# Lists of a four-layer graph network: which list is placed first, where their records are scattered, where spare rows are zeroed, and how semaphores are set between stages

**Trace summary.** The page is one execution under the profiler, slowest core; times in us unless marked ns, Lnnn a source line. Parts: engine busy times, 40 slices in busy tenths (PEclk is TensorE's granted clock), DMA queues, the critical chain, the costliest instruction groups (busy, mean ns, idle before and its releaser), DMA issues. The chain is left out here.

```text
span 6878.6 us, 95652 instructions
## 1 busy us (share of the span) xinstructions
PE 5189.3 (75%) x22373; PEld 3835.9 (56%) x22373; DVE 3880.8 (56%) x14558; ACT 2789.8 (41%) x8564; POOL 3802.8 (55%) x3879
## 2 busy tenths in 40 slices
PE   2658856997886257875898688727689988899798
PEld 1346644665665146663666466515346655799576
DVE  8757763334666620015887688761347753799522
ACT  0136553223444111114877478611321133799421
POOL 3777765773775267724776477577047730477100
PEclk9878867997887579997999899858779997555699
DMA  2024331112334255543445244400034430000000
GB/s 106 22 61 106 106 72 55 59 56 59 105 106 80 80 118 144 138 142 89 106 104 91 77 105 105 78 11 14 15 94 132 131 63 4 7 8 8 18 12 19
DMA packets 329804, 499.82 MB, mean 73 GB/s; under 512 B 113600, under 2 KB 235147, under 8 KB 328716
## 3 DMA queue, kind: packets, MB, share of 16 engines
q0 software_dynamic: 161536, 325.25, 19.9%
q1 hardware_dynamic: 159036, 154.93, 8.1%
q10 hardware_dynamic: 8784, 14.76, 0.6%
HBM read 423.03 MB, written 71.62 MB: 72 GB/s over the span
## 5 line engine op out<-in xcount | busy, mean ns | idle before, releaser
L957 PE MATMUL e_psO<-e_ROWS,e_S 128*128 128x257 f32 (+3 forms) x4080 | 1263.8, 437 | 5.7 <-DVE e_ROWS L1039 5.1
L862 POOL DMA_INDIRECT e_ROWS<-table,src_other x840 | 823.0, 980 | 370.8 <-issue 238.6
L862 POOL DMA_INDIRECT e_ROWS<-table,dst_other x880 | 848.3, 964 | 281.3 <-issue 227.0
L957 PEld LDWEIGHTS e_psO<-e_ROWS,e_S 128*128 128x128 f32 x4080 | 826.7, 235 | 77.5 <-DVE e_ROWS L1039 7.7
L914 ACT ACTIVATE e_VAL<-e_S,e_FAR 128x128 f32<-128x128 f32 x2160 | 696.2, 390 | 242.2 <-DVE e_FAR L1116 225.7
L988 PE MATMUL e_psS<-ident,e_S 128*128 128x128 f32 x2040 | 509.9, 339 | 197.0 <-DVE e_S L1128 192.3
L2325 POOL DMA_INDIRECT e_ROWS<-table,src_other x420 | 400.9, 955 | 351.2 <-POOLq L83 223.5
L1626 PE MATMUL m_psA<-XT,m_W 128*128 x1440 | 408.7, 441 | 210.1 <-DMA m_W<-in_fw 142.4
L872 ACT ACTIVATE e_ST<-e_psS 128x256 f32<-128x256 f32 x1020 | 388.7, 381 | 391.7 <-PE e_psS L988 389.8
L988 PEld LDWEIGHTS e_psS<-ident,e_S 128*128 128x128 f32 x2040 | 280.7, 168 | 433.2 <-DVE e_S L1128 386.2
L1689 DVE SCALAR_TENSOR_TENSOR X<-m_psB,gates,X 128x256 f32 x275 | 133.1, 484 | 682.4 <-PE m_psB L1650 668.0
(11 more groups left out here) (484 smaller groups left out, 10743.5 us busy)
## 6 DMA issues: line engine op xcount, KB each, us to landing
m_W<-in_mW SPq DMA_DIRECT2D x64, 1024.0 KB, 9.9
e_ROWS<-table,src_other POOLq DMA_INDIRECT x1260
e_ROWS<-table,dst_other POOLq DMA_INDIRECT x880
src_table<-os_fill ACTq DMA_DIRECT2D x20, 672.0 KB
e_FE<-src_table SPq DMA_DIRECT2D x210, 64.0 KB, 2.1
m_job_rec<-in_attr POOLq DMA_DIRECT2D x20, 512.0 KB
rows<-pt_zeros SPq DMA_DIRECT2D x4, 2048.0 KB
m_XR<-rows SPq DMA_DIRECT2D x32, 256.0 KB
```

Of the source, the lines that this page charges most:

```text
L862: pool.indirect_dma_start(out=ROWS[:, v, i, :], out_offset=None, in_=table, in_offset=bass.IndirectOffsetOnAxis(ap=other[:, c:c + 1], axis ...
L957: ins = pe.matmul(psO[:, v % 2, i % each, 0:tw], S[:, v, i, :], ROWS[:, v, i, :], start=(shared or i == 0), stop=(shared or i == G - 1))
```

**Old kernel.**

- median of 3 runs: 6874.62 us (6871.37 to 6895.58)
- the profiled execution: 6880.44 us, span 6878.6 us
- mean granted TensorE clock: 0.823
- TensorE matmul busy: 5189.3 us (75%)
- VectorE busy: 3880.8 us (56%)
- GpSimd busy: 3802.8 us (55%)
- ScalarE busy: 2789.8 us (41%)

**Computes.**

```python
for layer in range(4):
    # graph part: for each edge a weight, then a sum over the edges of a node
    #   layers 0 and 1: weights from src and dst rows, summed by src
    #   layer 2 (two rounds): softmax over the edges of a dst node, summed by dst
    #   layer 3: msg = x_j[dst] * (edge_attr_64 @ G.T), summed by src; then three residual blocks
    ...
    # feed-forward part
    #   layer 0: 6 experts, two per token     layer 1: 8 experts of 256x1024x256, two per token
    #   layer 2: one network for the best half of the tokens
    #   layer 3: a second graph (32768 router edges) scores 4 experts
    ...
def _L1_ffn_ref(x, Wr, br, ln_g, ln_b, W1, b1, W2, b2):
    probs = softmax(x @ Wr + br); top_p, top_idx = top_k(probs, 2)
    h = gelu(einsum('end,edh->enh', xe, W1) + b1)
    y = einsum('enh,ehd->end', h, W2) + b2
    return (weights[:, :, None] * sel).sum(axis=1)
```

**Change tried.**

- `place_edges` for the destination list (391 columns) moves to the second stage of all, with the `Spread` matrix products and the job of source words in it; the router list (256 columns) moves to layer 1, beside the sending of token rows. The source words that GpSimd scatters in the second stage are 124 columns (88 before), and in `t0` 114 (131 before, as 97 columns there went to `Spread`, now 78).
- Destination records go out in `f0`, `k1`, `c1`, `m1` (36, 26, 6, 323 columns); attributes in `t2`, `f2`, `k3`, `k5`, `m5`, `t6` (52, 34, 44, 38, 152, 71); router records in `m3`, `r6`, `o6` (66, 130, 60). `p5` has no job (96 columns before).
- The zero rows of `rows3` are written in `f2` and no longer in `pt3`.
- A stage's semaphores are cleared at the start of the following stage, whose own are others, and are set to one by five engines in turn.

```diff
     def block(self):
-        for sem in self.sems:
-            if not any(sem is z for z in self.from_zero):
-                self.nc.gpsimd.sem_inc(sem, 1)
-        self.nc.all_engine_barrier()
+        nc = self.nc
+        if Stage.ended:
+            nc.clear_and_free_semaphores(Stage.ended)
+        Stage.ended = self.sems
+        engines = (nc.vector, nc.scalar, nc.sync, nc.gpsimd, nc.tensor)
+        set_to_one = [sem for sem in self.sems if not any(sem is z for z in self.from_zero)]
+        for n, sem in enumerate(set_to_one):
+            engines[n % len(engines)].sem_inc(sem, 1)
+        nc.all_engine_barrier()
...
 def finish_attention
+        if clear is not None:
+            @block.sync
+            def _(sp):
+                sp.wait_ge(order, 1 + 1)
+                per_part = clear.shape[0] // P - 1
+                by_part = clear[0:per_part * P, :].rearrange("(p c) d -> p c d", p=P)
+                starts = range(0, per_part, TG)
+                for c in starts:
+                    w = min(TG, per_part - c)
+                    sp.dma_start(by_part[:, c:c + w, :], zeros[:, 0:w, :]).then_inc(cleared, 16)
+                sp.wait_ge(cleared, 1 + 16 * len(starts))
...
 def place_tokens
-            pool.memset(zeros[:], 0.0).then_inc(zeroed, 1)
...
-            for q in range(parts):
-                sp.dma_start(by_part[:, q * w:(q + 1) * w, :], zeros[:]).then_inc(cleared, 16)
-            sp.wait_ge(cleared, 1 + 16 * parts)
...
 def atom_tables, residual_blocks, project_out
+        @block.gpsimd
+        def _(pool):
+            for scatter in scatters:
+                scatter.run(pool)
...
 def program
-                place_edges(nc, k, "or", a["rdst"], a["rsrc"], rtable, r_row[:], r_rec[:], r_tile[:],
-                            r_hot[:], r_edges, jobs=[by_pool(2)], begins=r_begins[:], spread=by_pe(0))
+                place_edges(nc, k, "od", a["dst"], a["src"], dst_table, dst_row[:], dst_rec[:], by_dst[2][:],
+                            by_dst[3][:], edges, jobs=[by_pool(2)], begins=dst_begins[:], spread=by_pe(0))
...
-                place_edges(nc, k, "od", a["dst"], a["src"], dst_table, dst_row[:], dst_rec[:], by_dst[2][:],
-                            by_dst[3][:], edges, jobs=[(Send, XR[:], to[:], rows3)], begins=dst_begins[:])
+                place_edges(nc, k, "or", a["rdst"], a["rsrc"], rtable, r_row[:], r_rec[:], r_tile[:],
+                            r_hot[:], r_edges, jobs=[(Send, XR[:], to[:], rows3)], begins=r_begins[:])
             expert_groups(nc, k, "m3", rows3, results3, expert_of[:], a["mW1"], a["mb1"], a["mW2"], a["mb2"],
-                          a["affine"], ACT.Gelu, jobs=[(Scatter, dst_row[:], dst_rec[:], dst_table, edges, 0, m)])
+                          a["affine"], ACT.Gelu, jobs=r_part(0))
```

More of the change, by code:

```diff
@@ L44 @@
 CODE = 2 * P
-IN_TABLE = 97
-IN_ROUTER = 88
+IN_TABLE = 78
+IN_LIST = 124
 F32 = mybir.dt.float32
@@ L57 @@
 class Stage:
+    ended = []
     def __init__(self, nc, ctx, tag):
@@ L91, in stage @@
         yield st
-    nc.clear_and_free_semaphores(st.sems)
 def need(eng, sem, it, back, per=1):
@@ L1176, in _, with finish_attention @@
                     dve.wait_ge(gathered[v][i], 16 * n_loop)
-def finish_attention(nc, k, tag, acc, na, hd, elus, guard, jobs=()):
+def finish_attention(nc, k, tag, acc, na, hd, elus, guard, jobs=(), clear=None):
     f1 = hd + 1
@@ L1190, in finish_attention @@
         scatters = [kind(st, f"job{n}", *job) for n, (kind, *job) in enumerate(jobs)]
+        cleared = st.sem("cleared")
         block = st.block()
+        if clear is not None:
[9 more added lines that the diff above has]
+                sp.wait_ge(cleared, 1 + 16 * len(starts))
         @block.gpsimd
@@ L1701, in place_tokens @@
     n_groups = expert_of.shape[1]
-    per_part = rows.shape[0] // P - 1
-    parts = 4
     with stage(nc, tag) as st:
@@ L1724, in place_tokens @@
         spare = st.sb("spare", [P, 1])
-        zeros = st.sb("zeros", [P, per_part // parts, D])
         psum = st.ps("psum", [P, 2, 512])
-        order, summed, iota_made, zeroed, cleared, ranked = (
-            st.sem(s) for s in ("order", "summed", "iota_made", "zeroed", "cleared", "ranked"))
+        order, summed, iota_made, ranked = (st.sem(s) for s in ("order", "summed", "iota_made", "ranked"))
         block = st.block()
@@ L2170, in dve_last, with atom_tables @@
         return dve.scalar_tensor_tensor(out=dst, in0=src, scalar=0.0, in1=ex, op0=ALU.max, op1=ALU.add)
-def atom_tables(nc, k, tag, w, b, table, acc):
+def atom_tables(nc, k, tag, w, b, table, acc, jobs=()):
     kc = D // P
@@ L2191, in atom_tables @@
             st.sem(s) for s in ("w_in", "turned", "turned_out", "made", "pre_out", "ready", "stored", "own"))
+        scatters = [kind(st, f"job{n}", *job) for n, (kind, *job) in enumerate(jobs)]
         block = st.block()
+        @block.gpsimd
+        def _(pool):
+            for scatter in scatters:
+                scatter.run(pool)
         @block.sync
@@ L2424, in _, with residual_blocks @@
                     dve.wait_ge(gathered[v][i], 16 * n_loop)
-def residual_blocks(nc, k, tag, acc, VT, r1, b1, r2, b2):
+def residual_blocks(nc, k, tag, acc, VT, r1, b1, r2, b2, jobs=()):
     kc = D // P
@@ L2550, in _, with project_out @@
             dve.wait_ge(updated, 1 + nb * NTG * kc)
-def project_out(nc, k, tag, VT, w, b):
+def project_out(nc, k, tag, VT, w, b, jobs=()):
     kc = D // P
@@ L2681, in program @@
 def program(nc, a, out):
+    Stage.ended = []
     with ExitStack() as ctx:
@@ L2717, in program @@
         r_rec = late.enter_context(nc.sbuf_tensor("r_rec", [rb, rm, 2], I32))
-        till_e4 = ExitStack()
-        src_row = till_e4.enter_context(nc.sbuf_tensor("src_row", [pb, m], I32))
+        dst_row = late.enter_context(nc.sbuf_tensor("dst_row", [pb, m], I32))
+        dst_rec = late.enter_context(nc.sbuf_tensor("dst_rec", [pb, m, 2], I32))
+        src_row = late.enter_context(nc.sbuf_tensor("src_row", [pb, m], I32))
         table0 = nc.dram_tensor("table0", (NP, 260), F32, kind="Internal").ap()
@@ L2729, in program @@
                 summed = front.enter_context(nc.psum_tensor("src_sum", [P, 512], F32))[:, 0:s_cols]
-                cuts = [0, 3 * NT, 3 * NT + IN_TABLE, 3 * NT + IN_TABLE + IN_ROUTER, m]
+                cuts = [0, 3 * NT, 3 * NT + IN_TABLE, 3 * NT + IN_TABLE + IN_LIST, m]
                 def by_pe(n):
@@ L2749, in program, with d_part @@
             edge_pass(nc, k, "e0", table0, *S, near[:], acc[:], guard=True)
[L2750 to L2755, removed]
+            d_cuts = [0, 36, 62, 68, m]
+            def d_part(n):
+                return [(Scatter, dst_row[:], dst_rec[:], dst_table, edges, d_cuts[n], d_cuts[n + 1])]
+            finish_attention(nc, k, "f0", acc[:], 4, 64, 2, True, jobs=d_part(0))
         with (nc.sbuf_tensor("XT1", [P, D // P, NP], F32) as XT, nc.sbuf_tensor("logits1", [P, NT, 6], F32) as lg,
               nc.sbuf_tensor("gates1", [P, 6, NT], F32) as gates):
-            tokens(nc, k, "k1", XT[:], lg[:], a["rw2"], a["rb2"], hidden=(a["rw1"], a["rb1"]), jobs=s_part(1))
-            choose(nc, k, "c1", lg[:], gates[:], probs=True, renorm=False, jobs=s_part(2))
+            tokens(nc, k, "k1", XT[:], lg[:], a["rw2"], a["rb2"], hidden=(a["rw1"], a["rb1"]), jobs=d_part(1))
+            choose(nc, k, "c1", lg[:], gates[:], probs=True, renorm=False, jobs=d_part(2))
             feed_forward(nc, k, "m1", XT[:], a["ew1"], a["eb1"], a["ew3"], a["eb3"], gates[:], ACT.Relu,
[L2762 to L2769, removed]
+                         mid=(a["ew2"], a["eb2"]), jobs=d_part(3))
         ne = a["mW1"].shape[0]
@@ L2773, in program, with s_part, r_part @@
         rows3 = nc.dram_tensor("rows3", (n_groups * SG + P, D), F32, kind="Internal").ap()
+        s_cuts = [0, 52, 86, 130, 168, 320, m]
+        def s_part(n):
+            return [(StreamScatter, src_row[:], a["attr"], src_table, edges, s_cuts[n], s_cuts[n + 1])]
+        r_cuts = [0, 66, 196, rm]
+        def r_part(n):
+            return [(Scatter, r_row[:], r_rec[:], rtable, r_edges, r_cuts[n], r_cuts[n + 1])]
+        with nc.sbuf_tensor("acc2", [P, NT, 258], F32) as acc, nc.sbuf_tensor("near2", [P, NT, 2], F32) as near:
+            table = nc.dram_tensor("table2", (NP, 258), F32, kind="Internal").ap()
+            make_table(nc, k, "t2", a["W1"], a["a1f"], a["a1n"], table, near[:], bias=a["b1"], jobs=s_part(0))
+            edge_pass(nc, k, "e2", table, *S, near[:], acc[:])
+            finish_attention(nc, k, "f2", acc[:], 2, 128, 1, False, jobs=s_part(1), clear=rows3)
         results3 = nc.dram_tensor("results3", (n_groups * SG, D), F32, kind="Internal").ap()
@@ L2776, in program @@
               nc.sbuf_tensor("weight3", [P, 2, NT], F32) as weight,
-              nc.sbuf_tensor("dst_row", [pb, m], I32) as dst_row, nc.sbuf_tensor("dst_rec", [pb, m, 2], I32) as dst_rec,
```

(20 more changed lines are left out.)

**After the run.** Change in run time: -0.99%.

| | before | after |
|---|---|---|
| median | 6872.99 us (4 runs, 6858.18 to 6895.58) | 6807.17 us (4 runs, 6802.95 to 6810.45) |
| ratio | | 0.9901, 95% interval 0.9873 to 0.9929 |
| span of the profiled execution | 6878.6 us | 6808.6 us |
| mean granted TensorE clock | 0.823 | 0.825 |
| TensorE, VectorE, ScalarE, GpSimd busy | 5189.3, 3880.8, 2789.8, 3802.8 us | 5141.3, 3867.1, 2786.5, 3857.3 us |

The change makes the kernel faster by 66 us, 1.0%. The busy times hardly move; the work is the same and waits less.

A forecast was written before the change was run, and what follows sets the result against it. Stages between barriers each count by their own end, m3 being the largest term; -83 - 37 - 10 + 36 - 22 - 14 + 25 = -105 us gives about 6770 us, range 6700 to 6840.

The forecast's parts named there:

- The expert stage: In m3, 325 fewer scatter columns free 413 us of slowed work, 1,440 matmuls at 4.4 per us taking 330 us: minus 83 us.
- The supposition that TensorE waits for weights: In m3, TensorE was supposed to wait for weights that share the DMA engines with the scatters; part of the minus 83 us.
- Semaphores: At stage starts, about 0.08 us each for some 580 over 40 stages; one engine in five leaves minus 37 us.
- The second stage: GpSimd's 124 columns at about 1.35 us, where 88 took 134 us, end it after some 170 us: plus 36 us.
- `t0`, where GpSimd sends the rest of the source words: The stage t0 follows GpSimd's 131 columns; 17 fewer give minus 22 us.
- Placing the shorter list later: Placing the shorter router list later gives minus 14 us.
- Zero rows out of `pt3`: After pt3, the next stage starts behind the zero stores, at 2359.9 with VectorE done at 2348.6: minus 10 us.
- the other stages that receive scatters: The other stages given scatter columns look long enough to hold them; plus 25 us allowed for contention and overhang.
- The prediction's way to the other side: t2, f2, k3, t6, r6, o6 slow by a fifth, plus 100 us, overhang 40, m3 stays weight-bound: near 6930 us; slower: chance 0.03.

The follow-up runs named there:

- e4: Not a run but a stage of the kernel, a pass over the edges; its first round took 585.5 us before the change and 580.1 us after.

**Why the prediction came out as it did.**

It forecast minus 105 us, to 6770 us; measured were minus 66 us, to 6807 us, within the range. The main cause was named rightly: destination records no longer pass through the expert stage `m3` while that stage loads 2 MB of weights per group. `m3` fell from 618.9 to 518.1 us. With all 391 columns put back there, and 66 router columns moved to `p5`, it took 651.1 us, and the whole kernel was 0.5% slower than the one before. The total came as near as it did in part by luck: stages that receive scatters cost 45 us more than was allowed for them, semaphores and the second stage 15 us more each, while `m3` gained 18 us more than forecast and stages that were not counted some 30 us.

**The expert stage: forecast minus 83 us, measured minus 101.** The rate with destination records and without was read rightly, 3.5 and 4.4 matmuls per us. The term was too small because it counted only the 325 columns by which the scattering shrinks, as if the 66 router columns that remain cost as much as destination columns. They cost nothing that shows: in the 60 us in which 48 of them go out TensorE ran 260 matmuls, and 261 in the kernel that sent destination records of 64 a column there; beside full destination columns it ran 205. With all 391 columns the forecast's own sum gives 497 us of slowed work, some 1,733 matmuls, which at 4.4 per us take 394 us: minus 103 us. The supposition that TensorE waits for weights was half right. The wait that ends last is for token rows and their 2 KB of scale factors, 106 of 400 us; these stand in the queue behind the weights, and a weight block landed after 10.4 us and not 5.9.

**What in the scatters does it is open.** It isn't GpSimd's issuing: with 391 indirect DMAs of 16 or of 64 destination records `m3` took 517.7 and 517.2 us, as if there were none. Nor is it the amount of data, as the scatter queue fills 2.0% of the DMA engines' time. With 128 destination records it took 619 to 664 us, and with these 128 records sent to neighbouring rows 607. But number and rate alone don't decide it either: router records go out 128 at a time each 1.26 us too, and the loads don't slow. It shows as some packets of the loads that take far longer (one in twenty over 480 ns, median 159 ns either way). The Trainium skill, in DMA: Bandwidth & Descriptors, section Queues, rings and completion order, says that a DMA engine takes turns between the queues that have work for it, a whole packet at a time. By that rule the scatters cost the loads turns; but the traces have 32 scatter packets for each indirect DMA with 16, 64 and 128 records and with router records alike, and the loads suffer only beside 128 destination records, so turns alone are not it. What is left is where the records go: the edges are sorted by `dst`, so a column's destination records lie close together (on 47 stretches of 512 bytes, router records on 115). That is a guess that fits the runs; none tests it alone.

**Semaphores: forecast minus 37 us, measured minus 22 in the gaps between stages (63.9 to 41.5 us).** With this part alone on the kernel before the gaps fell to 43.1 us. The price of one was right, 78 ns of GpSimd in the trace; their number was not, 501 and not some 580. Missed was also that the clearing of the ended stage's semaphores and two barriers stay on GpSimd, and that with alternating sets the cleared ones no longer lie in one range: stages with few semaphores start later, not earlier (`c3` 1.05 us and not 0.96), and `s7` by 0.7 us.

**The second stage: forecast plus 36 us, measured plus 51.** The forecast multiplied the columns by 1.35 us. Its 124 columns took 1.44 us each, and GpSimd ended the stage: VectorE was done at 132 us and GpSimd at 182. Beside VectorE's placing loop on 391 columns an issue takes 1.06 to 1.69 us, alone 0.96. The timeline after the change shows both, in the loop and behind it:

```profile
169.85 1.69 POOL L177 DMA_INDIRECT src_words<-src_word,src_row  x1 [0.30 <-issue]
171.84 1.07 POOL L177 DMA_INDIRECT src_words<-src_word,src_row  x1 [0.30 <-issue]
173.22 1.69 POOL L177 DMA_INDIRECT src_words<-src_word,src_row  x1 [0.30 <-issue]
...
240.42 0.96 POOL L177 DMA_INDIRECT src_words<-src_word,src_row  x1 [0.30 <-issue]
```

The Trainium skill, in SBUF — State Buffer, section SBUF: two separate sides, states that GpSimd and VectorE share one pair of ports, that a VectorE instruction in a two-port mode holds it to its end, as does one with two inputs in SBUF against a GpSimd instruction that reads SBUF, and that GpSimd can't write the descriptors of its DMAs while a two-port mode runs. The trace agrees in kind: the issues of 1.69 us lie beside a scan of two inputs and a predicated copy, while from 110 to 130 us, beside VectorE instructions with one input tile and per-partition scalars, an issue takes 0.96 us as if alone.

**`t0`, where GpSimd sends the rest of the source words: forecast minus 22, measured minus 17.** Its last issue ended 21 us earlier, at 147 and not 168 us, but the drain instruction behind it took 9.4 us with 114 columns and 2.3 with 131, and it now ends the stage. **Placing the shorter list later: forecast minus 14, measured minus 9.** The sending of token rows and its drain end at 78.7 us where VectorE is done at 69.5, so a shorter list helps only down to there. **Zero rows out of `pt3`: forecast minus 10, measured minus 11.5.**

**The step that failed: the other stages that receive scatters "look long enough", with 25 us for contention and overhang.** The finish of layer 1's attention (`f2`), the feed-forward of layer 2 (`m5`) and the residual blocks (`r6`) grew by 20.3, 22.5 and 21.9 us, 65 together, and two more by 5. With the jobs of the three left out they took 39.2, 193.8 and 163.3 us, as before the change within 0.3 us, with the zero rows still written in `f2`. It is overhang: GpSimd works longer than the stage's own engines. It takes 5 to 9 us until the first attribute records are in, then 1.31 to 1.48 us for a column and not 1.27, then the landing and the drain. For `m5` that is 8.6 us to the first issue, 152 columns to 207.5, and 216.6 at the end, where TensorE is done at 195. In `r6` 130 columns of 1.39 us end at 181 us where VectorE is done at 164; at 1.27 us they would have ended at 166. The prediction compared columns with lengths read from the page and left out the head, the tail and the dearer issue.

Against it stand gains that it didn't count: `p5` 10.6 us (its 96 columns with their tail had ended it) and `c1` 2.9 us (its columns had ended it, and records that already lie in SBUF start 2.8 us earlier than streamed ones). `k1` gained 3.0 us though GpSimd ended long before it in both; it takes the same 53.1 us with no columns at all, so streamed records had cost it 3 us, and how is open. The 5.5 us of `e4` are not the change's: the stage took 580.8 us in the kernel that has only the new semaphores, and 585.2 in the changed kernel without the three jobs.

The prediction's way to the other side, in which the stages that receive columns lose a fifth and `m3` gains nothing, didn't come about: of its six stages `t2`, `k3`, `t6` and `o6` changed by -1.8, +1.5, +0.5 and +2.3 us, and only `f2` and `r6` grew, by the overhang above. Its own terms also don't give its 6930 us: minus 105 without the 83 us of `m3`, with 140 in place of the 25, is plus 93, so 6968 us.

**What to carry to other kernels.**

Background scatters of single small records were cheap in a stage bound by compute (`m1`, 447.8 us without its 323 columns and 450.5 with them). In one that streams weights one list was dear, far beyond its share of bytes or DMA time, and another of the same record size and pace was not; so look at when the loads land beside each list, and test with half the records before moving anything. When background work is spread over stages with barriers, size each share by the host's own end minus the head, the landing and the drain, and price a column as it runs beside that stage's VectorE work, since every us past the host's end is paid in full. A gap between stages is paid by the engine that clears and sets the semaphores; spreading the sets helps only stages that have many.

**What was not expected of the hardware.**

- The slowing of loads by destination records isn't proportional: none at 64 records per 1.20 us (517.2 us), 101 to 146 us at 128 records per 1.26 us. Router records, 128 of 8 bytes per 1.26 us as well, slow nothing (260 matmuls in 60 us, against 261 with 64 destination records and 205 with 128).
- Its size differs between the traces: `m3` with all destination records took 618.9 us in the first and 663.9 and 651.1 us in two on another chip. The kernel before, which has these scatters, took 6873, 6926 and 6845 us in the three sets of runs.
- After its last indirect DMA has landed GpSimd needs a drain before the barrier, and its length doesn't simply grow with the columns. For records out of SBUF it took 0.5 us behind 6 columns, 2.2 behind 26, 5.0 behind 60, 7.9 behind 96 and 9.4 behind 114, but 1.5 behind 122, 1.7 behind 124 and 2.2 behind 130. Why it falls between 114 and 122 no run here shows.
- The granted clock of `m3` was lower where TensorE idled more: 0.88 to 0.93 in the windows with 128 destination records, 1.00 in those without; 26 us of the gain came this way.
